# A decoder layer with 16 experts: the second batch's last normalisation taken chunk by chunk, and the copy of the turned scores moved between two high parts

**Trace summary.** How to read it: one execution, slowest core, us unless ns; L and a number is a source line. 1 busy time by engine, 2 the same in 40 slices (tenths; PEclk the granted TensorE clock), 3 DMA queues, 4 the chain that set the end, 5 groups by cost and what they waited for, 6 DMA issues and landing times.

```text
span 218.2 us, 4410 instructions
## 1 busy us (share of the span) xinstructions
PE 209.2 (96%) x1392; PEld 174.8 (80%) x1392; DVE 161.0 (74%) x441; ACT 132.1 (61%) x254; POOL 92.4 (42%) x81
## 2 busy tenths in 40 slices
PE   7999999998998999999999999999999999999994
PEld 2776767676686889789899899899898898898893
DVE  3679987778568548888898776686785785786764
ACT  3548888869622614667866675675765765675240
POOL 7799999105002010157435733624614615615000
PEclk9999999999999999999999999999999999999999
DMA  6995420000000000022342243043053142110002
GB/s 196 302 397 174 140 94 0 0 5 3 0 0 0 3 0 3 2 53 94 144 142 54 95 144 140 5 144 120 24 144 103 41 144 74 70 48 0 0 0 98
DMA packets 8062, 17.45 MB, mean 80 GB/s; under 512 B 960, under 2 KB 3184, under 8 KB 7920
## 3 DMA queue, kind: packets, MB, share of 16 engines
q1 hardware_dynamic: 7616, 16.97, 23.7%
q10 hardware_dynamic: 432, 0.31, 0.5%
HBM read 16.75 MB, written 0.52 MB: 79 GB/s over the span
## 4 chain that ended last, share of the span: by engine, by line
PE 79%; DVE 11%; ACT 4%; issue 3%; POOL 1%; DVEq 0%; ACTq 0%; POOLq 0%
PE PS L1252 35%; PE PS L1268 20%; PE PS L1136 3%; PE PS L1121 3%; PE PS L990 2%; ACT pr L494 2%; DVE masked L783 2%; PE PS L1076 2%; PE PS L1109 2%; PE PS L1297 2%; PE PS L1089 2%; PE PS L1062 1%; DVE qpar L685 1%; PE PS L1066 1%; PE PS L974 1%
## 5 line engine op out<-in xcount | busy, mean ns | idle before, releaser
L335 POOL TENSOR_TENSOR WLg<-raw_g,WHg 128x1024 fp32r<-128x1024 f32 x16 | 38.4, 2397 | 69.3 <-ACT WHg L464 69.2
L1252 PE MATMUL PS<-XH,WHg 128*128 128x512 f32 x120 | 47.1, 392 | 0.0
L1252 PE MATMUL PS<-XL,WHg 128*128 128x512 f32 x120 | 46.9, 391 | 0.0
L1252 PE MATMUL PS<-XH,WLg 128*128 128x512 f32 x120 | 46.7, 389 | 0.0
L912 DVE TENSOR_SCALAR pt<-pt 128x512 f32<-128x512 f32 x30 | 23.7, 789 | 20.8 <-ACT pt L588 20.8
L1268 PE MATMUL PS<-WLd,HH 128*128 128x256 f32 x120 | 34.0, 283 | 0.0
L1268 PE MATMUL PS<-WHd,HL 128*128 128x256 f32 x120 | 34.0, 283 | 0.0
L1268 PE MATMUL PS<-WHd,HH 128*128 128x256 f32 x120 | 33.9, 282 | 0.0
L594 ACT ACTIVATE HH<-pt 128x512 fp32r<-128x512 f32 x30 | 18.9, 630 | 18.6 <-DVE pt L916 18.6
L588 ACT ACTIVATE pt<-PS,bup 128x512 f32<-128x512 f32 x30 | 20.6, 687 | 13.4 <-PE PS L1252 13.2
L494 ACT ACTIVATE pr<-masked,nmax 128x128 f32<-128x128 f32 x64 | 23.9, 444 | 7.2 <-DVE nmax L783 7.2
(11 more groups left out here) (189 smaller groups left out, 370.1 us busy)
## 6 DMA issues: line engine op xcount, KB each, us to landing
raw_g<-we_d SPq DMA_DIRECT2D x16, 512.0 KB, 3.8
raw_w<-we_d SPq DMA_DIRECT2D x16, 256.0 KB, 2.7
ctxT<-ctxT_d SPq DMA_DIRECT2D x1, 1024.0 KB, 9.8
ctx_sb<-ctx_d SPq DMA_DIRECT2D x1, 1024.0 KB, 11.9
wqkv<-wqkv_d SPq DMA_DIRECT2D x3, 256.0 KB, 4.1
out_d<-x SPq DMA_DIRECT2D x4, 128.0 KB, 2.2
rows<-rows_d SPq DMA_DIRECT2D x1, 264.0 KB, 6.7
x<-x_d ACTq DMA_DIRECT2D x2, 128.0 KB, 2.9
```

The source lines that it names most:

```text
L335: g.tensor_tensor(WLg[slot][:, :, :, :].rearrange("p k g f -> p (k g f)"), raw_g[slot][:, :], WHg[slot][:, :, :, :].rearrange("p k g f -> ...
L1252: i = t.matmul(PS[:, 2 * m + part, :], w[slot][:, k, part, m * P:(m + 1) * P], xx[:, k, :], start=(n == 0), stop=(n == 3 * KD - 1))
```

**Timings so far.**

| | us |
|---|---|
| median of 3 runs | 220.34 (220.12 to 220.5) |
| the profiled execution, own time | 219.93 |
| the profiled execution, span | 218.2 |
| TensorE matmul busy | 209.2 (96%) |
| TensorE weight load busy | 174.8 (80%) |
| VectorE busy | 161.0 (74%) |
| ScalarE busy | 132.1 (61%) |
| GpSimd busy | 92.4 (42%) |

**Reference program.**

```python
def reference(x, ctx, ...):
    x = x + attention(layernorm(x), Wq, bq, Wk, bk, Wv, bv, Wo, bo)   # 16 heads, causal
    x = x + cross_attention(layernorm(x), ctx, mask)                  # 512 context rows
    x = x + ffn(layernorm(x), ...)
    return x

def ffn(x, router_weight, router_bias, gate_up_proj, gate_up_proj_bias, down_proj, down_proj_bias):
    logits = x @ router_weight.T + router_bias
    top_val, top_idx = jax.lax.top_k(logits, 4)
    router_scores = zeros_like(logits).at[arange(T)[:, None], top_idx].set(softmax(top_val))
    gate_up = einsum('th,ehd->etd', x, gate_up_proj) + gate_up_proj_bias[:, None, :]   # all 16 experts
    gate, up = minimum(gate_up[..., ::2], 7.0), clip(gate_up[..., 1::2], -7.0, 7.0)
    glu = gate * sigmoid(gate * 1.702)
    out = einsum('etd,edh->eth', (up + 1.0) * glu, down_proj) + down_proj_bias[:, None, :]
    return (out * router_scores.T[:, :, None]).sum(axis=0)
```

**Patch.** VectorE and GpSimd take the variance and the power -0.5 of chunks 2 and 3 of the last normalisation one by one, where they were taken together; chunk 2's starts ahead of chunk 3's residual sum. On TensorE the two transposes of chunk 2 are followed by one half (gate) of expert 0's second gate and up product for the first batch, and those of chunk 3 by the other half (up). ScalarE copies the turned scores between the two high parts of expert 0's hidden values, where it copied them after both.

```diff
@@ GpSimd
             rstds(2)
             rstds(3)
-            rstds(4)
+            for c in (2, 3):
+                pool.wait_ge(stat_done, c + 4)
+                g.tensor_tensor(rstd[:, c:c + 1], ve[:, c:c + 1], half[:, c:c + 1], ALU.pow).then_inc(rstd_done, 1)
@@ ScalarE, expert()
                 high(0)
-                high(1)
                 if isinstance(e, int) and e == 0:
                     act.wait_ge(scoreT_ps, 1)
                     a.activation(scoreT[:, :], PS[0:ROWS3, 6, :], ACT.Copy).then_inc(scoreT_done, 1)
+                high(1)
@@ VectorE
+            def variance(c):
+
+                dve.wait_ge(bn_done, 2 * NC + c + 1)
+                link(v_.bn_aggr(mv[:, c, :], stats[:, c, :]))
+                v_.tensor_scalar(ve[:, c:c + 1], mv[:, c:c + 1, 1], EPS, None, ALU.add).then_inc(stat_done, 1)
...
             context_out(2)
             context_stats(2)
+            variance(2)
             context_out(3)
             context_stats(3)
-            variances(4, (2, 3))
-            normalise(x3, 5, (2, 3))
+            variance(3)
+            normalise(x3, 5, (2,))
+            normalise(x3, 6, (3,))
@@ TensorE
-            def first_gate_up(b, m):
+            def first_gate_up(b, m, parts=range(2)):
...
-                for part in range(2):
+                for part in parts:
...
             for j in range(QC):
                 pe.wait_ge(xn_done, NC + 3 * QC + j + 1)
                 turn_chunk(xn, QC + j, (6, 4)[j])
-            first_gate_up(0, 1)
+                first_gate_up(0, 1, (j,))
             logits_of(2, (2,))
             logits_of(3, (3,))
```

**Predicted.** TensorE was taken to set the time where the change acts; 0.25 us from the first place and 0.35 us from the second sum to 0.6 us, taking 220.34 to about 219.75 us, range 219.35 to 220.2.

**After the run.** New time over old: 0.9956, so close to no change.

The change made the kernel faster by 0.44%: 219.05 us (median of 22 runs) against 220.12 us (22 runs of the kernel before), ratio 0.9956 with a 95% interval of 0.9946 to 0.9967.

A forecast was written before the change was run, and what follows sets the result against it.

The forecast's parts named there:

- the first place: Normalisation of chunks 2 and 3 with their transposes on TensorE: forecast to gain 0.25 us net.
- a stall of 0.42 us: TensorE idle before the transposes of chunks 2 and 3; forecast to go, as chunk 2 is normalised at about 77.8 us.
- the switches: One more change between matmul and transpose on TensorE from splitting the matmuls, estimated to cost 0.15 to 0.2 us in all.
- Chunk 3's low part: Forecast to be there near 80.9 us, before chunk 3's logits near 81.1.
- The second place: ScalarE's score copy moved between expert 0's high parts: 0.36 us wait before the bias matmuls goes, net 0.35 us.
- the second low part: Ends at 91.30 us, down matmuls needing it began at 91.69: at most 0.39 us to be had before that wait binds.
- the weights of expert 2: Low part landing at 94.50 us, used at 94.57; forecast to move earlier as ScalarE's queue in front is shorter.
- the gain reaches the end: The experts behind run with no gap on TensorE, so a gain of these stages should reach the end.

**Why the prediction was wrong.**

The main cause of the gain is the chunk-by-chunk normalisation together with the transposes set among the matmuls. It shortened the stage from expert 0's first gate and up matmul to the first one of its second batch from 4.94 to 4.29 us, and by itself, without the moved copy, it made the kernel 219.43 us against 220.27 us (ratio 0.9956, 0.9939 to 0.9973). The moved copy is worth 0.36 us by the trace.

The forecast time was 219.75 us and the measured one is 219.05. Of these 0.70 us, 0.22 are no fault of the reasoning: the forecast started from a median of three runs, 220.34 us, where 22 runs gave 220.12. The rest is the gain, which was put too low.

**The step that failed: the first place was put at 0.25 us net and brought 0.65 us.** Its terms were a stall of 0.42 us less about 0.17 us of switching between matmuls and transposes. The stall was mis-sized in two ways, and the trace of the kernel before shows both.

First, the 0.42 us in brackets is idle time after the modelled end of the last matmul. But matmuls of 256 columns last 0.28 us and start every 0.12 us. The timeline of the kernel before shows the last matmul, and chunk 2's pair of transposes by itself (asked for 78.9 to 79.05 us):

```profile
78.15 0.28 PE L1219 MATMUL PS<-XH,WLg 128*128 128x256 f32 x1
...
78.85 0.44 PE L981 MATMUL PS<-ident,xn 128*128 128x128 f32 x2 [0.42 <-DVE xn L652]
```

That is 0.70 us, and in the kernel after the same pair stands at 78.30 and 78.42, 0.12 us apart. So the transposes came 0.58 us sooner behind that matmul, not 0.42. The Trainium skill, "TensorE: Matmul & The Clock Gate", Part 2 ("What happens when you issue a matmul"), says that one matmul's drain overlaps the fill of the next; this trace agrees, with 0.28 us of duration at 0.12 us of spacing, as far as the profile's modelled ends go.

Second, the row of four transposes, for which the prediction had no wait of its own, hid another one. Asked for narrow windows, the weight loads of the kernel before show chunk 2's pair at 78.85 and chunk 3's only at 79.17. VectorE's two `xn` operations, 0.74 us together from 78.38, end at 79.12:

```profile
78.85 0.20 PEld L981 LDWEIGHTS PS<-ident,xn 128*128 128x128 f32 x2 [0.62 <-DVE xn L652]
...
79.17 0.20 PEld L981 LDWEIGHTS PS<-ident,xn 128*128 128x128 f32 x2
...
78.38 0.74 DVE L652 TENSOR_SCALAR xn<-x,mv,rstd 128x256 f32<-128x256 f32 x2 [0.80 <-POOL rstd L309]
```

The four transposes therefore took 0.52 us from their start to the next matmul (78.85 to 79.37), and 0.14 + 0.13 us in the kernel after. That is another 0.25 us. A part of it is the slower start behind a wait: there the first weight load and the first matmul both start at 78.85, whereas with no wait the load was at 78.32, ahead of its transpose at 78.42. With the interleave alone, the next matmul starts 0.20 us after a pair of transposes behind such a wait (78.90 to 79.10), and 0.14 us without it, so this part is 0.06 us of the 0.25, and about 0.19 us are the wait for chunk 3.

**What the switches cost was half as much as estimated.** The first matmul behind a transpose is followed after 0.20 instead of 0.12 us, so one more pair cost 0.08 us; the way back, 0.12 to 0.13 us, cost nothing that shows. The estimate was 0.15 to 0.2 us.

**Chunk 3's low part was forecast to come before its logits, and came a little late.** It was ready at 80.61 us, as TensorE saved more and reached the logits sooner: 0.10 us of waiting. The sum of the first place is 0.58 + 0.25 - 0.08 - 0.10 = 0.65 us.

**Chunk by chunk and the interleave need each other.** With the interleave alone the kernel took 220.23 us against 220.27: chunk 2's normalisation still waited for chunk 3's statistics, so the same 0.42 us stood ahead of the transposes. The wait for chunk 3 did go: from the first transpose to the first logits TensorE took 1.93 instead of 2.03 us. But the logits took 0.91 instead of 0.81 us, as chunk 3's low part came late. With the normalisation split but the four transposes in a row, the trace shows 0.44 us of gain, and TensorE's weight loads wait 0.3 us for chunk 3. With both, half a gate and up product fills that time, and the trace shows 0.73 us. How the gain divides between the two rests on one trace each, as the times do not tell the kernel with the split alone (219.62 us) from the one with both (ratio 0.9956 for either).

**The second place came out at the size that was forecast, but not by the terms of the forecast: that is partly luck.** Moving the copy was put at 0.35 us: the idle 0.36 us ahead of the bias matmuls would go, and the second low part, which leaves 0.39 us, would not be waited for. With the copy alone moved, the trace shows a gain of 0.36 us, made up otherwise. The last gate and up matmul ahead of the bias matmuls was this one:

```profile
90.36 0.40 PE L1252 MATMUL PS<-XH,WLg 128*128 128x512 f32 x1
```

The bias matmuls start 0.75 us behind it, at 91.11, and with the copy moved 0.23 us behind it (90.74 to 90.97). So the idle time in brackets was too small here too: the bias matmuls start 0.53 us sooner in their stage, not 0.36. That is more than the 0.39 us that the second low part leaves, so the down matmuls do wait for it: they and what follows lose 0.20 + 0.10 us. And 0.13 us come back from expert 2 on; the forecast said only that the weights of expert 2 would come earlier, and had no term for it. There GpSimd's low weights had ended at 94.50 us in the kernel before, just ahead of their first use at 94.57, and the second matmul followed after 0.32 us; in the kernel after they end at 93.54, the use is at 93.86, and the second matmul follows after 0.23 us. No run holds these weights back, so this cause of the 0.13 us is argued and not shown. Together it is 0.53 - 0.20 - 0.10 + 0.13 = 0.36 us. The time of that kernel, 219.91 us with a ratio of 0.999 (0.9966 to 1.0013), is too small a difference to show it.

**That the gain reaches the end was right.** From expert 2's first matmul on, the distance to the last accumulation is 120.55 us before and 120.41 after: nothing is given back.

The sum by the corrected terms, 0.65 + 0.36 = 1.01 us, is what the two traces show, and the medians differ by 1.07 us.

**What to carry to other kernels.**

Size a stall of a pipelined engine by the starts of its instructions, not by the idle time in brackets: here one row said 0.42 us and the change won back 0.58 us, and another said 0.36 us and the matmuls behind it came 0.53 us sooner. Look into rows that stand for several instructions (x4) over a narrow window before summing, as they can hide a second wait for the next piece of the same input. Splitting a producer into chunks and setting the consumer's other work between the chunks are one change: done alone, the interleave gave nothing and the split only a part, by the traces.

**What was unexpected of the hardware.**

GpSimd's power costs nearly the same for one column as for two: 0.55 and 0.66 us for 128x1, 0.69 us for 128x2. Splitting it therefore added 0.52 us of GpSimd work, which was free here because the engine had stood idle for 5.20 and 1.18 us ahead of the two.

A restart behind a wait has a price of its own. In the kernel after, the first down matmul behind its wait is followed after 0.23 us (90.88 to 91.11), where the kernel before needed 0.12 us, and from there to expert 2's gate and up it took 2.98 instead of 2.88 us. With the copy alone moved it is the same (0.22 and 2.98 us). So this wait cost TensorE about 0.1 us more than it put off the start, and the one ahead of a pair of transposes 0.06 us (0.20 instead of 0.14 us to the next matmul).
